# The first two matmuls of a graph kernel: staged fp32 operands taken directly, in place of their rounded copies

## The chip, the cores and the metric

The kernel runs on the 8 cores of one Trainium2 chip. Every core does the same program on its own 16 of 128 graphs. The metric is the device time of the slowest core, in microseconds (us).

## The reference

`x` holds 128 graphs of 64 rows with 512 features, `adj` is one 64x64 0/1 matrix with a full diagonal. Each graph passes through one attention-like layer, a residual add and a layer norm:

```
z_l = einsum('bnd,ed->bne', h, W_lang);  z_g = einsum('bnd,ed->bne', h, W_grav);  v = einsum('bnd,ed->bne', h, W_V)
zn  = z_l / max(norm(z_l), EPS)
A_l = max(einsum('bnd,bmd->bnm', zn, zn), 0) * not_eye
d2  = max(sq + sq' - 2 * einsum('bnd,bmd->bnm', z_g, z_g), 0);  A_g = exp(-d2 / (2 sigma^2)) * not_eye
K   = w_l * row_stochastic(A_l * mask) + (1 - w_l) * row_stochastic(A_g * mask)
out = einsum('bnd,ed->bne', einsum('bnm,bmd->bnd', K, v), W_O)
x   = layernorm(x + out)
```

## The kernel before

A core's 1024 rows are two groups (`g`) of 512 rows. `x` comes in transposed (`xT`), in four chunks (`c`) of 128 features by 512 rows; a weight also has four chunks of 128 by 512. TensorE (PE) multiplies operands of type fp32r, a rounded fp32. To keep precision each operand is split into a rounded part `hi` and the remainder `lo`, and each product is done as three matmuls into one PSUM bank: hi x hi (n = 0), hi x lo (n = 1) and lo x hi (n = 2). ScalarE (ACT) writes `hT_hi` from the staged `xT`; VectorE (DVE) writes the `hi` of W_lang and both `lo` parts.

Each engine has its own program, written out by hand, and semaphores tie them together; nothing is scheduled by a compiler. PE's program begins with `warm_up(3, 15)`: three matmuls of zeros and fifteen of a constant pattern (`ripple`), each 256 columns wide, whose results are never used. Then `z_first` makes z for the language weight, group 0: four accumulators (`j` = 0 to 3, the PSUM banks `ring`), chunk by chunk as the data lands. The first chunk of `xT` and of W_lang is loaded in two halves of 256 columns each, with a semaphore for each half (`first_h_loaded`, `first_w_loaded`), and each half is rounded by itself (`first_h_hi_ready` and `h_hi_ready`; `first_w_hi_ready` and `w_hi_ready`). The accumulators j = 0 and 1 need only the first half of W_lang's columns, 2 and 3 the second half. So chunk 0, n = 0 is four products of 256 columns (j = 0, 1 on the first half of the rows, then on the second half) and two of 512 (j = 2, 3). Chunk 0's n = 1 and n = 2 have four products of 512 columns each. Next comes `z_ahead`, the first chunk for W_grav, whose accumulators lie in the banks `aux`, `cross_T` and `gram`, and then the other chunks.

Later come the Gram matrices (L481), their transposes, c = W_V x W_O (L341), v = h x c (L440) and the output product (L469), and at the end the layer norm of the last tile on DVE, ACT and GpSimd. The DMA queue of SyncE (SP) issues nearly all the loads; before it loads W_V over the staged W_lang it waits for `w_lo_ready`.

Of the kernel before, what the change touches and what calls it, by code (L numbers as in the profile page):

```python
# [13 lines left out]
P = 128  # L14
# [4 lines left out]
def adj_resnorm(nc, x, xT, wT_lang, wT_grav, w_v, wT_o, adj, gate_logit, log_sigma, out):  # L19
    GRAPHS, N, D = x.shape  # L20
    DC = D // P
# [5 lines left out]
    HALVES = (slice(0, HALF), slice(HALF, D))  # L27
# [15 lines left out]
    with ExitStack() as ctx:  # L43
        def sb(name, shape, dt=F32):
            return ctx.enter_context(nc.sbuf_tensor(name, shape, dt))
# [4 lines left out]
        def sem(name):  # L50
            return ctx.enter_context(nc.semaphore(name))
# [12 lines left out]
        stage = [sb(f"stage{i}", [P, DC, D]) for i in range(4)]  # L64
        W_SLOT, XT_SLOT, ROWS_SLOT = (0, 2, 0, 1), (1, 3), (2, 3)
# [61 lines left out]
        stage_loaded = [[sem(f"stage_loaded{i}_{c}") for c in range(DC)] for i in range(4)]  # L127
        first_w_loaded = [sem(f"first_w_loaded{h}") for h in range(2)]
        first_h_loaded = [sem(f"first_h_loaded{h}") for h in range(2)]
        first_w_hi_ready = sem("first_w_hi_ready")  # L130
        first_h_hi_ready = sem("first_h_hi_ready")
        rows_loaded = [sem(f"rows_loaded{g}") for g in range(GROUPS)]
# [55 lines left out]
        def slot_of(job):  # L188

            return job if job < RING else job - len(SPARE)  # L190
# [4 lines left out]
        def bank(name):  # L195

            b = SPARE[name] if name in SPARE else ring[slot_of(JOB[name]) % RING]
            return b[:, 0:HALF] if name[0] in ("v", "out") and len(name) == 4 else b[:, :]
# [24 lines left out]
        @block.sync  # L223
        def _(sp):
            def load(slot, c, src):
                sp.dma_start(stage[slot][:, c, :], src).then_inc(stage_loaded[slot][c], 16)

            for half, cols_ in enumerate(HALVES):
                sp.dma_start(stage[XT_SLOT[0]][:, 0, cols_], xT[0, 0][:, cols_]).then_inc(first_h_loaded[half], 16)
            load(W_SLOT[GRAV], 0, wT_grav[0])  # L230
            for c in range(1, DC):
                load(XT_SLOT[0], c, xT[0, c])
                load(W_SLOT[LANG], c, wT_lang[c])
            for c in range(1, DC):
                load(W_SLOT[GRAV], c, wT_grav[c])
            for c in range(DC):
                load(XT_SLOT[1], c, xT[1, c])
            sp.wait_ge(w_lo_ready[LANG], DC)
            for c in range(DC):
                load(W_SLOT[VAL], c, w_v[c])  # L240
            sp.wait_ge(h_lo_ready[0], DC)
            for c in range(DC):
                load(W_SLOT[OUT], c, wT_o[c])
            sp.wait_ge(w_lo_ready[GRAV], DC)
            sp.dma_start(rows[0][:, :, :], x_rows[0].rearrange("t p d -> p t d")).then_inc(rows_loaded[0], 16)
            for a in range(2):
                sp.dma_start(adj_own[a * N:(a + 1) * N, :], adj).then_inc(small_loaded, 16)
            sp.dma_start(scal[:, 0:1], gate_logit.partition_broadcast(P)).then_inc(small_loaded, 16)
            sp.dma_start(scal[:, 1:2], log_sigma.partition_broadcast(P)).then_inc(small_loaded, 16)
            sp.wait_ge(h_lo_ready[1], DC)  # L250

            sp.dma_start(rows[1][:, :, :], x_rows[1].rearrange("t p d -> p t d")).then_inc(rows_loaded[1], 16)
            for g in range(GROUPS):
                for t in range(TILES):
                    if (g, t) == LAST:
                        continue
                    sp.wait_ge(out_ready[g], t + 1)
                    sp.dma_start(out_rows[g, t], rows[g][:, t, :]).then_inc(out_stored, 16)
            g, t = LAST
            sp.wait_ge(last_ready[1], 1)  # L260
            sp.dma_start(out_rows[g, t][:, HALVES[1]], rows[g][:, t, HALVES[1]]).then_inc(out_stored, 16)
            sp.wait_ge(out_stored, 16 * (GROUPS * TILES + 1))
# [66 lines left out]
        def _(pe):  # L329
# [14 lines left out]
            def warm_up(zero, rippled):  # L344
                zero_weights = nc.const_aps.tensor(0.0, (P, P), F32).bitcast(F32R)
                zero_rows = nc.const_aps.tensor(0.0, (P, 2 * P), F32).bitcast(F32R)
                for _ in range(zero):
                    pe.matmul(gram[:, 0, :, :], zero_weights, zero_rows, start=True, stop=True)
                pe.wait_ge(ripple_ready, 2)
                rows_ = ripple[:, :, :].rearrange("p n s -> p (n s)")  # L350
                for _ in range(rippled):
                    pe.matmul(gram[:, 0, :, :], rows_[:, 0:P], rows_, start=True, stop=True)
# [9 lines left out]
            def z_ahead(g, w):  # L362

                for n in range(3):
                    if n != 1:
                        pe.wait_ge((w_hi_ready if n == 0 else w_lo_ready)[w], 1)
                    for j in range(DC):
                        z_products(g, w, j, 0, (n,))

            def z_first():  # L370

                w, g = LANG, 0
                operands = ((w_hi, hT_hi), (w_hi, hT_lo), (w_lo, hT_hi))

                def product(c, n, j, cols_=slice(0, D), start=False):
                    a, b = operands[n]
                    pe.matmul(bank(("z", g, w, j))[:, cols_], a[w][:, c, j * P:(j + 1) * P], b[g][:, c, cols_],  # L377
                              start=start, stop=False, skip_group_check=j < DC // 2)

                pe.wait_ge(first_w_hi_ready, 1)  # L380
                pe.wait_ge(first_h_hi_ready, 1)
                for j in range(DC // 2):
                    product(0, 0, j, HALVES[0], start=True)
                pe.wait_ge(h_hi_ready[g], 1)
                for j in range(DC // 2):
                    product(0, 0, j, HALVES[1])
                pe.wait_ge(w_hi_ready[w], 1)
                for j in range(DC // 2, DC):
                    product(0, 0, j, start=True)
                for c in range(DC - 1):  # L390
                    for n in range(len(operands)):
                        if (c, n) == (0, 0):
                            continue
                        pe.wait_ge((w_hi_ready[w], h_lo_ready[g], w_lo_ready[w])[n], c + 1)
                        if n == 0:
                            pe.wait_ge(h_hi_ready[g], c + 1)
                        for j in range(DC):
                            product(c, n, j)
                    if c == 0:
                        z_ahead(g, GRAV)  # L400
                c = DC - 1
                pe.wait_ge(w_lo_ready[w], DC)
                pe.wait_ge(h_lo_ready[g], DC)
                for j in range(DC):
                    for n, (a, b) in enumerate(operands):
                        last = pe.matmul(bank(("z", g, w, j)), a[w][:, c, j * P:(j + 1) * P], b[g][:, c, :],  # L406
                                         start=False, stop=(n == 2), skip_group_check=j < DC // 2)
                    last.then_inc(ring_filled, 1)
# [22 lines left out]
            def v_job(name):  # L431

                _, g, t = name[:3]
                tile, cols_ = slice(t * P, (t + 1) * P), columns_of(name)
                take(name)
                for c in range(DC):
                    if JOB[name] == JOB["v", 0, 0]:
                        pe.wait_ge(ring_drained, JOB["c", c] + 1)
                    for n, (a, b) in enumerate(((hT_hi, c_hi), (hT_hi, c_lo), (hT_lo, c_hi))):
                        last = pe.matmul(bank(name), a[g][:, c, tile], b[:, c, cols_],  # L440
                                         start=(c == 0 and n == 0), stop=(c == DC - 1 and n == 2))
                last.then_inc(ring_filled, 1)
# [69 lines left out]
                                     start=True, stop=True)  # L512
                last.then_inc(kT_filled, 1)

            warm_up(3, 15)
            z_first()
            for j in range(DC):
                z_job(0, GRAV, j)
# [504 lines left out]
def build_program(shapes):  # L1023
    nc = bass.Bass("TRN2", target_bir_lowering=False)
    args = [nc.dram_tensor(name, shape, F32, kind="ExternalInput").ap() for name, shape in shapes.items()]
    out = nc.dram_tensor("out", shapes["x"], F32, kind="ExternalOutput").ap()
    adj_resnorm(nc, *args, out)
    return nc
# [32 lines left out]
```

## Time and profile before

| | |
|---|---|
| median of 3 runs | 106.58 us (106.51 to 108.95) |
| profiled execution | 106.77 us, the slowest core's span 105.2 us |
| spans of the 8 cores | 103.9 to 105.2 us |
| PE busy, slowest core | 98.5 us, 94% |
| DVE busy | 70.4 us, 67% |
| ACT busy | 47.0 us, 45% |

The profile is of one execution, and its page of core 3, the slowest. Its span runs from the core's first to its last instruction; the 1.57 us between span and time lie outside. The 108.95 is a disturbed execution, which is not compared with the others.

### The profile page before, as it was taken

How to read it: one execution, taken by the hardware profiler on the slowest of the kernel's cores; microseconds unless marked ns; L12 is line 12 of the kernel's file. 1: busy time of each engine (PE TensorE's matmuls, PEld its weight loads, DVE VectorE, ACT ScalarE, POOL GpSimd, SP SyncE). 2: the span in 40 equal slices, each digit the busy share in tenths (PEclk: the TensorE clock that was granted, in tenths of full speed). 3: DMA queues.
4: the chain of work that ended last, by engine and by line, in shares of the span. 5: the costliest groups of instructions: out<-in, count | busy, mean ns of one | idle time of the engine just before them, and what ended most of it. 6: DMA issues, size and time to landing. Idle time of an engine off the chain costs nothing.

```text
span 105.2 us, 1742 instructions; the slowest of 8 cores (103.9 to 105.2 us)
## 1 busy us (share of the span) xinstructions
PE 98.5 (94%) x483; PEld 83.1 (79%) x483; DVE 70.4 (67%) x150; ACT 47.0 (45%) x92; POOL 17.7 (17%) x55
## 2 busy tenths in 40 slices
PE   5979999999999999999999999999999999999910
PEld 5858888888889888888888798888888888889900
DVE  1066896799770977858448733976468998576970
ACT  2433452987543842222263322722245055846280
POOL 6100002000010000064000000055000505813540
PEclk9999999999999999999999999999999999999998
DMA  0799999999992000000000000000000011161225
GB/s 5 221 231 291 271 288 344 311 313 190 338 317 94 0 0 6 0 0 0 0 0 0 0 0 6 0 3 0 0 0 0 0 45 58 40 228 37 100 100 199
DMA packets 6552, 10.62 MB, mean 101 GB/s; under 512 B 1040, under 2 KB 1808, under 8 KB 6544
## 3 DMA queue, kind: packets, MB, share of 16 engines
q1 hardware_dynamic: 6112, 10.13, 31.9%
q10 hardware_dynamic: 432, 0.39, 1.1%
q8 instruction: 4, 0.07, 0.3%
q14 instruction: 4, 0.03, 0.1%
HBM read 8.42 MB, written 2.10 MB: 100 GB/s over the span
## 4 chain that ended last, share of the span: by engine, by line
PE 90%; DMA 4%; DVE 1%; issue 1%; POOLq 1%; DVEq 0%
PE ring L440 21%; PE ring L358 21%; PE ring L341 10%; PE ring L377 8%; PE gram L481 7%; PE ring L469 6%; PE gram L358 5%; DMA stage<-wT_lang 4%; PE aux L358 3%; PE cross_T L358 3%; PE ring L406 3%; PE aux L502 1%; PE aux L511 1%; PE cross_T L492 1%; POOLq L43 1%
## 5 line engine op out<-in xcount | busy, mean ns | idle before, releaser
L576 ACT ACTIVATE w_hi<-ring 128x512 fp32r<-128x512 f32 (+1 forms) x13 | 7.3, 564 | 15.3 <-PE ring L440 10.2
L754 DVE TENSOR_TENSOR w_lo<-ring,w_hi 128x512 fp32r<-128x512 f32 (+1 forms) x13 | 8.4, 649 | 8.4 <-ACT w_hi L576 8.3
L440 PE MATMUL ring<-w_hi,hT_hi 128*128 128x512 f32 (+1 forms) x36 | 13.3, 369 | 0.0
L440 PE MATMUL ring<-w_lo,hT_hi 128*128 128x512 f32 (+1 forms) x36 | 13.2, 367 | 0.0
L440 PE MATMUL ring<-w_hi,hT_lo 128*128 128x512 f32 (+1 forms) x36 | 13.2, 366 | 0.0
L576 ACT ACTIVATE zT<-ring 128x512 fp32r<-128x512 f32 x12 | 7.2, 598 | 12.4 <-PE ring L358 10.4
L358 PE MATMUL ring<-hT_hi,w_hi 128*128 128x512 f32 x32 | 12.5, 392 | 0.0
L358 PE MATMUL ring<-hT_lo,w_hi 128*128 128x512 f32 x32 | 12.5, 390 | 0.0
L358 PE MATMUL ring<-hT_hi,w_lo 128*128 128x512 f32 x32 | 12.5, 390 | 0.0
L758 DVE TENSOR_TENSOR w_lo<-stage,w_hi 128x512 fp32r<-128x512 f32 x16 | 10.6, 687 | 0.5 <-ACT w_hi L568 0.5
L754 DVE TENSOR_TENSOR zT<-ring,zT 128x512 fp32r<-128x512 f32 x12 | 8.2, 689 | 1.8 <-ACT zT L576 1.7
L481 PEld LDWEIGHTS gram<-zT 128*128 128x128 f32 x64 | 8.1, 191 | 0.7 <-issue 0.4
L568 ACT ACTIVATE w_hi<-stage 128x512 fp32r<-128x512 f32 x12 | 7.2, 627 | 3.0 <-DMA stage<-wT_grav 3.0
L481 PE MATMUL gram<-zT 128*128 128x256 f32 x64 | 8.4, 284 | 0.0
L782 DVE TENSOR_TENSOR half_sym<-gram,cross 64x256 f32<-64x256 f32 x8 | 3.4, 422 | 6.8 <-ACT cross L590 6.7
L440 PEld LDWEIGHTS ring<-w_hi,hT_hi 128*128 128x128 f32 x36 | 6.8, 188 | 1.3
L440 PEld LDWEIGHTS ring<-w_hi,hT_lo 128*128 128x128 f32 x36 | 6.8, 188 | 1.2
L440 PEld LDWEIGHTS ring<-w_lo,hT_hi 128*128 128x128 f32 x36 | 6.8, 188 | 1.2
L358 PEld LDWEIGHTS ring<-hT_hi,w_lo 128*128 128x128 f32 x32 | 6.0, 188 | 1.3
L358 PEld LDWEIGHTS ring<-hT_hi,w_hi 128*128 128x128 f32 x32 | 6.0, 188 | 1.2
L358 PEld LDWEIGHTS ring<-hT_lo,w_hi 128*128 128x128 f32 x32 | 6.0, 188 | 1.2
L341 PE MATMUL ring<-w_hi 128*128 128x512 f32 x16 | 6.3, 394 | 0.0
(142 smaller groups left out, 193.1 us busy)
## 6 DMA issues: line engine op xcount, KB each, us to landing
stage<-x SPq DMA_DIRECT2D x2, 1024.0 KB, 9.4
stage<-xT SPq DMA_DIRECT2D x7, 256.0 KB, 9.4
out<-stage SPq DMA_DIRECT2D x7, 256.0 KB, 2.1
stage<-wT_grav SPq DMA_DIRECT2D x4, 256.0 KB, 8.7
stage<-w_v SPq DMA_DIRECT2D x4, 256.0 KB, 5.4
stage<-wT_o SPq DMA_DIRECT2D x4, 256.0 KB, 7.6
stage<-wT_lang SPq DMA_DIRECT2D x3, 256.0 KB, 7.7
stage<-xT SPq DMA_DIRECT2D x2, 128.0 KB, 3.9
```

What stands on the lines that cost most here:

```text
L341: last = pe.matmul(psum, a, b, start=(n == 1), stop=(n == 3 * len(pairs)))
L358: last = pe.matmul(bank(("z", g, w, j)), a[w][:, c, j * P:(j + 1) * P], b[g][:, c, :], start=(c == 0 and n == 0), stop=(c == DC - 1 and n ...
L377: pe.matmul(bank(("z", g, w, j))[:, cols_], a[w][:, c, j * P:(j + 1) * P], b[g][:, c, cols_], start=start, stop=False, skip_group_check=j ...
L406: last = pe.matmul(bank(("z", g, w, j)), a[w][:, c, j * P:(j + 1) * P], b[g][:, c, :], start=False, stop=(n == 2), skip_group_check=j < DC ...
L440: last = pe.matmul(bank(name), a[g][:, c, tile], b[:, c, cols_], start=(c == 0 and n == 0), stop=(c == DC - 1 and n == 2))
L469: last = pe.matmul(bank(name), a[:, t, :], b[:, t, cols_], start=(n == 0 and not seeded), stop=(n == 2), skip_group_check=seeded)
L481: last = pe.matmul(gram[:, t, :, :], zT[w][:, c, 0, tile], zT[w][:, c, :, tile], start=(t % 2 == 0 and c == 0), stop=False, skip_group_che ...
L568: act.activation(w_hi[w][:, c, :], stage[W_SLOT[w]][:, c, :], ACT.Copy).then_inc(w_hi_ready[w], 1)
L576: act.activation(dst, bank(name), ACT.Copy).then_inc(hi_written, 1)
L754: dve.tensor_tensor(dst, bank(name), hi_part.bitcast(F32), ALU.subtract).then_inc(ring_drained, 1)
L758: dve.tensor_tensor(w_lo[w][:, c, :], stage[W_SLOT[w]][:, c, :], w_hi[w][:, c, :].bitcast(F32), ALU.subtract).then_inc(w_lo_ready[w], 1)
L782: dve.tensor_tensor(half_sym[a * N:(a + 1) * N, :, w, :], own(gram, a, slice(0, TILES), 0), cross[a * N:(a + 1) * N, :, w, :].bitcast(F32) ...
```

## The change

The first two products of `z_first` (j = 0 and 1, n = 0, first half of the rows) no longer take `w_hi` and `hT_hi`. They take the staged halves of W_lang and `xT` themselves, in fp32, and wait only for the two loads. A full fp32 product holds what the three split products hold together. So, for j = 0 and 1, the products n = 1 and n = 2 of chunk 0 skip the first half of the rows and become 256 columns wide. The last direct product raises a new semaphore, which SP awaits before it loads over the staged W_lang. The warm-up loses four of its fifteen `ripple` matmuls.

```diff
@@ sync
             for c in range(DC):
                 load(XT_SLOT[1], c, xT[1, c])
+            sp.wait_ge(first_direct_done, 1)
             sp.wait_ge(w_lo_ready[LANG], DC)
@@ z_first
+                pe.wait_ge(first_w_loaded[0], 16)
+                pe.wait_ge(first_h_loaded[0], 16)
+                for j in range(DC // 2):
+                    last = pe.matmul(bank(("z", g, w, j))[:, HALVES[0]], stage[W_SLOT[w]][:, 0, j * P:(j + 1) * P],
+                                     stage[XT_SLOT[g]][:, 0, HALVES[0]], start=True, stop=False, skip_group_check=True)
+                last.then_inc(first_direct_done, 1)
                 pe.wait_ge(first_w_hi_ready, 1)
                 pe.wait_ge(first_h_hi_ready, 1)
-                for j in range(DC // 2):
-                    product(0, 0, j, HALVES[0], start=True)
@@ z_first, chunks 0 to 2
                         for j in range(DC):
-                            product(c, n, j)
+                            product(c, n, j, HALVES[1] if c == 0 and j < DC // 2 else slice(0, D))
@@ PE's program
-            warm_up(3, 15)
+            warm_up(3, 11)
             z_first()
```

PE's program before, from the last warm-up matmuls to the first of `z_ahead`. `ring0` to `ring3` are the accumulators j = 0 to 3; the semaphores awaited stand in brackets.

```order
L352 MATMUL gram<-ripple 128x256 x14
L377 MATMUL ring0<-hT_hi0,w_hi0 128x256 [waits first_w_hi_ready,first_h_hi_ready]
L377 MATMUL ring1<-hT_hi0,w_hi0 128x256
L377 MATMUL ring0<-hT_hi0,w_hi0 128x256 [waits h_hi_ready0]
L377 MATMUL ring1<-hT_hi0,w_hi0 128x256
L377 MATMUL ring2<-hT_hi0,w_hi0 128x512 [waits w_hi_ready0]
L377 MATMUL ring3<-hT_hi0,w_hi0 128x512
L377 MATMUL ring0<-hT_lo0,w_hi0 128x512 [waits h_lo_ready0]
L377 MATMUL ring1<-hT_lo0,w_hi0 128x512
```

The same place after the change, where the lines have moved by 2 (L379 is the L377 of before), and L385 is new:

```order
L354 MATMUL gram<-ripple 128x256 x10
L385 MATMUL ring0<-stage1,stage0 128x256 [waits first_w_loaded0,first_h_loaded0]
L385 MATMUL ring1<-stage1,stage0 128x256
L379 MATMUL ring0<-hT_hi0,w_hi0 128x256 [waits first_w_hi_ready,first_h_hi_ready,h_hi_ready0]
L379 MATMUL ring1<-hT_hi0,w_hi0 128x256
L379 MATMUL ring2<-hT_hi0,w_hi0 128x512 [waits w_hi_ready0]
L379 MATMUL ring3<-hT_hi0,w_hi0 128x512
L379 MATMUL ring0<-hT_lo0,w_hi0 128x256 [waits h_lo_ready0]
L379 MATMUL ring1<-hT_lo0,w_hi0 128x256
L379 MATMUL ring2<-hT_lo0,w_hi0 128x512
L379 MATMUL ring3<-hT_lo0,w_hi0 128x512
```

Two products take the staged tensors, the wait for the rounding stands behind them, and of the `lo` products those of `ring0` and `ring1` are half as wide. On SP's queue, after the change:

```order
L227 DMA stage2<-wT_grav 128x512 x3
L227 DMA stage3<-xT 128x512 x4
L227 DMA stage0<-w_v 128x512 [waits first_direct_done,w_lo_ready0]
L227 DMA stage0<-w_v 128x512 x3
L227 DMA stage1<-wT_o 128x512 [waits h_lo_ready0]
```

The new wait joins one that stood there.

## Rows read from the trace of the kernel before

**Rows 1.** The page: TensorE's granted clock in 40 slices, and the shares of the chain.

```profile
PEclk9999999999999999999999999999999999999998
...
PE 90%; DMA 4%; DVE 1%; issue 1%; POOLq 1%; DVEq 0%
```

**Rows 2.** Chain that ended last, core 3: start us, us, what.

```profile
1.06 4.25 DMA stage<-wT_lang
...
5.96 0.71 PE ring L377 x4
...
6.72 2.68 PE ring L377 x10
...
12.14 5.44 PE ring L377 x24
...
95.36 1.42 PE ring L440 x12
```

**Rows 3.** Spans of four cores.

```profile
core 0: 104.1 us, clock 0.994
...
core 3: 105.2 us, clock 0.996
core 4: 104.9 us, clock 0.989
core 5: 104.8 us, clock 0.986
```

**Rows 4.** PE in order of time, core 3: start us, us busy, what.

```profile
1.87 3.41 PE L352 MATMUL gram<-ripple 128*128 128x256 f32 x15
...
7.32 1.17 PE L377 MATMUL ring<-hT_lo,w_hi 128*128 128x512 f32 x4
8.33 1.08 PE L377 MATMUL ring<-hT_hi,w_lo 128*128 128x512 f32 x4
9.24 0.40 PE L358 MATMUL aux<-hT_hi,w_hi 128*128 128x512 f32 x1
```

**Rows 5.** ACT, then DVE, in order of time, core 3.

```profile
4.93 0.42 ACT L661 ACTIVATE hT_hi<-stage 128x256 fp32r<-128x256 f32 x1 [1.45 <-DMA stage<-xT]
5.61 0.42 ACT L661 ACTIVATE hT_hi<-stage 128x256 fp32r<-128x256 f32 x1 [0.27 <-DMA stage<-xT]
7.56 0.63 ACT L568 ACTIVATE w_hi<-stage 128x512 fp32r<-128x512 f32 x1 [1.54 <-DMA stage<-wT_grav]
...
5.41 0.29 DVE L918 CAST w_hi<-stage 128x256 fp32r<-128x256 f32 x1 [3.95 <-DMA stage<-wT_lang]
6.28 0.29 DVE L918 CAST w_hi<-stage 128x256 fp32r<-128x256 f32 x1 [0.58 <-DMA stage<-wT_lang]
6.49 0.68 DVE L765 TENSOR_TENSOR hT_lo<-stage,hT_hi 128x512 fp32r<-128x512 f32 x1
7.09 0.68 DVE L758 TENSOR_TENSOR w_lo<-stage,w_hi 128x512 fp32r<-128x512 f32 x1
```

**Rows 6.** PE in order of time, core 4.

```profile
1.88 3.41 PE L352 MATMUL gram<-ripple 128*128 128x256 f32 x15
5.08 1.91 PE L377 MATMUL ring<-hT_hi,w_hi 128*128 128x256 f32 x6
6.79 1.23 PE L377 MATMUL ring<-hT_lo,w_hi 128*128 128x512 f32 x4
...
8.78 0.40 PE L358 MATMUL aux<-hT_hi,w_hi 128*128 128x512 f32 x1
```

**Rows 7.** PE in order of time, core 0.

```profile
1.87 2.87 PE L352 MATMUL gram<-ripple 128*128 128x256 f32 x15
4.58 1.18 PE L377 MATMUL ring<-hT_hi,w_hi 128*128 128x256 f32 x6
...
7.92 0.47 PE L358 MATMUL aux<-hT_hi,w_hi 128*128 128x512 f32 x1 [0.21 <-ACT w_hi L568]
```

**Rows 8.** PE in order of time, core 5.

```profile
5.58 1.47 PE L377 MATMUL ring<-hT_hi,w_hi 128*128 128x256 f32 x6 [0.29 <-DVE w_hi L918]
```

More of the change, by code:

```diff
@@ L129, in adj_resnorm @@
         first_h_loaded = [sem(f"first_h_loaded{h}") for h in range(2)]
+        first_direct_done = sem("first_direct_done")
         first_w_hi_ready = sem("first_w_hi_ready")
```

## The prediction

> **What bounds the kernel now.** I read the chain that ended last first. TensorE has 90% of it [rows 1]. The DMA share, 4%, is one piece at the very start: the wait until 5.31 us for the first half of W_lang. From 5.96 us on the chain stays on PE [rows 2]. So only three kinds of change can move this kernel: less work on PE, an earlier start of its stream, or another clock.
>
> Then I compare cores, since the time is that of the slowest. Take the moment when `z_ahead` begins, the first product into `aux`, and subtract it from the span: 105.2 - 9.24 = 96.0 on core 3, 104.9 - 8.78 = 96.1 on core 4, 104.1 - 7.92 = 96.2 on core 0 [rows 3, 4, 6, 7]. The rest of the program takes the same 96.1 us whether it begins at 7.9 or at 9.2. Nothing behind that point takes back what is gained ahead of it, over a spread of 1.3 us; with this change no core gains more. The question is therefore only: when does each core, and above all the slowest, reach `aux`?
>
> **How core 3 comes to 9.24.** The first W_lang half lands at 5.31, the cast starts at 5.41, takes 0.29, and PE starts at 5.96 [rows 2, 5]. The second half is cast from 6.28, and the two 512-wide products follow at 6.72. VectorE's subtraction for `hT_lo` runs from 6.49 for 0.68 us to 7.17, and PE's n = 1 products start at 7.32 [rows 4, 5]. So up to 7.32 data decide; from there PE does. Four products of n = 1 take 8.33 - 7.32 = 1.01, four of n = 2 take 9.24 - 8.33 = 0.91.
>
> **The clock.** The granted clock is at 9 tenths or more in all slices but the last [rows 1], and still the matmuls of the first microseconds come half as fast. On core 4 fifteen `ripple` matmuls of 256 columns start within 5.08 - 1.88 = 3.20 us, 0.213 each, which is 1.2 GHz, and so do the 2048 columns of n = 0 (6.79 - 5.08 = 1.71 us) [rows 6]. Later 24 products of 512 columns take 5.44 us, 0.227 each, and twelve of 256 take 1.42, 0.118 each: the upper level, 2.4 GHz less a small extra [rows 2]. Core 0 rises before its warm-up ends: the same fifteen take 4.58 - 1.87 = 2.71 us [rows 7]. Core 4 rises only when n = 1 begins, about 7.0. Core 3's warm-up was all low: 3.41 us busy, as on core 4 [rows 4, 6]; its first four products of real data took 0.71 with a wait inside [rows 2], which the low level (4 x 0.213 = 0.85) cannot do, so it rose between them, in the pause or just behind. The rise comes at a different moment on each core, always after a stretch of PE work.
>
> **Part 1: four warm-ups fewer.** At the low level 4 x 0.213 = 0.85 us go, and the warm-up ends about 4.2 in place of 5.08. On core 3 this only makes the pause longer, since its data come at 5.31: worth nothing by itself. On core 4, whose data were there, real work starts 0.85 earlier.
>
> **Part 2: direct products.** On core 3 they start at 5.31 + about 0.1 = 5.4, or 0.56 ahead of 5.96, since the cast and its signal drop out. The trace holds no unrounded fp32 matmul. Lower bound: it streams like the rounded one, 0.118 us at the upper level, 0.213 at the low. Upper bound: it does all the partial products of two split operands, hi and lo each, which is four such matmuls, 0.47 and 0.85. I take the upper end, since the kernel's own way to this precision already takes three of these. Two of them take 0.94 us at the upper level: 5.4 to 6.34. Then come two products of 256 (0.24 us; their `hT_hi` is there at 5.61 + 0.42 = 6.03 [rows 5]) to 6.58, and then PE waits for the second W_lang half as before, until 6.72. So at the upper level the whole price is hidden by the pause, with 0.14 us to spare there and a further 0.1 before `hT_lo` at 7.32. An earlier n = 1 is not to be had: `hT_lo` at 7.17 hangs on the landing and on DVE.
>
> The Trainium skill (FP8 and Floating Point Precision, TensorE Precision Notes) gives true fp32 four passes through the array; by that estimate the sum would be what it is with my upper value.
>
> **Part 3: narrower products.** For j = 0, 1 the products n = 1 and n = 2 fall from 512 to 256 columns. n = 2 becomes 2 x 0.118 + 2 x 0.227 = 0.69 in place of 0.91. n = 1 had 0.10 more than n = 2 behind its wait; with the same extra it takes 0.79 in place of 1.01. `w_lo` is there at 7.09 + 0.68 = 7.77, before n = 1 would end at 8.11, and `w_hi` of W_grav at 7.56 + 0.63 = 8.19, before 8.80 [rows 5]. So core 3 reaches `aux` at 7.32 + 0.79 + 0.69 = 8.80: 0.44 us earlier.
>
> **Part 4: SP's new wait.** Behind it stand the loads of W_V and W_O, and all later ones. It asks for a PE product that ends by about 8 us at worst, and SP already waited there for the fourth `w_lo` of W_lang, which DVE writes after three more chunks have landed. Cost nothing; if that cover were gone, the W_V loads would wait for chunk 0 alone.
>
> **The other cores.** They must not take over as slowest. Core 4: direct products begin about 4.2 at the low level, up to the rise at 7.0 it does 2.8 x 1200 = 3360 of the columns ahead of `aux` (direct 2048, then 1536 and twice 1536, 6656 in all), and the other 3300 take 1.5 us: 8.5, a span of 104.6. Core 5 had its data like core 3 (start at 5.58, after a wait [rows 8]) but took part of n = 0 low. From 5.0 to a rise about 6.2 it does 1440 columns, then 5216 at 2200 per us take 2.4: 8.6, a span of 104.7. Core 3 has 105.2 - 0.44 = 104.8. All three lie together, and the slowest gains 0.4 us: 106.77 - 0.4 = 106.4 for the profiled execution. The median before lies 0.2 under that execution, so the forecast is 106.2 us.
>
> **Rivals.** (A) *The rise comes late, slower.* Mechanism: a core with late data has worked without a break up to 5.07 so far; now PE stands from 4.2 to 5.4 on core 3, 1.2 us in place of 0.9, and has done less before. If the clock then rises later, the direct products are the worst ones to run at the low level: two take 1.71 us. Point of decision: core 3 must do 6656 columns from 5.4. With a rise at time r it reaches `aux` at r + (6656 - 1200(r - 5.4))/2200; this is 9.24 for r = 7.3. Rise before 7.3, gain; after it, loss. If it stayed low throughout chunk 0 the end would be 5.4 + 6656/1200 = 10.95, 1.7 us late. Taking the middle between these, r = 9.1, `aux` begins at about 10.1 and the time is 107.4. For it: the time is the worst of eight rises, and core 4 did rise only about 7.0 with the longer warm-up. Against: core 4 rose in spite of it, the new products fill PE without pauses, and the three times before differ little apart from the disturbed one, so late rises were rare. The Trainium skill (TensorE: Matmul & The Clock Gate, What's actually happening) says that the default state is the throttled one and that activity releases it; less activity ahead of the data is what this rival needs, and by that rule its time holds. Core 0 against core 4, the same work and another rise, agrees that the moment isn't the program's alone.
>
> (B) *The gain stays on cores that don't matter.* If the slowest core is, like core 5, one that runs the direct products low and then rises in time, it gives up in them what the `lo` products save: about 0.1 us. Time 106.5. For it: three cores lie within 0.4 us of the slowest. Against: core 3's gain is the DVE chain's, which the clock doesn't touch.
>
> (C) *The change doesn't do what it says*, and the direct products stream like rounded ones: core 3 is the same (it waits for `hT_lo` anyway), cores 4 and 5 gain up to 1.2 us more. Time 106.1, within the forecast.
>
> **Numbers.** Forecast with (C) 0.55, for 105.9 to 106.4; (B) 0.18, for 106.4 to 106.7; (A) 0.27, 106.7 to 108.3. The range 105.9 to 107.6 leaves out the late third of (A) and a little below. 2%, about what a measurement of this kernel tells from no change, is 2.1 us: no case reaches 104.4, and only the far end of (A), or a second cost with it, reaches 108.7. Faster 0.01, same 0.95, slower 0.04.
>
> **What the next profile would show.** Right: on a late-data core L385 starts some 0.1 us after the first half lands, its two products end by about 6.4, the 512-wide products still wait for the second half, n = 1 plus n = 2 take 1.5 in place of 1.9 us, and span less start of `aux` is still 96.1. Wrong: direct products of 0.85 us or more each, n = 1 at half rate, or a slowest core whose `aux` comes after 9.3. A price of the direct product above 0.59 us at the upper level would push n = 1 beyond 7.32 and eat the gain.

## The result, and the profile after

The changed kernel takes 108.06 us (median of 4, 108.03 to 108.36) against 106.57 (median of 4 with the one added since; 106.51 to 108.95). The ratio is 1.0141, with an interval of 1.0121 to 1.0162: 1.5 us slower, where 0.4 us faster was forecast, and outside the range. Executions in which the granted clock of some cores fell to about 0.82, at 116 us and more, are left out of every comparison, and the ratios also leave out those more than 1.5% above the fastest of the same kernel (with the kernel before, the late ones counted further down).

The page and the chain first, of core 0, now the slowest.

```profile
PEclk9999999999999999999999999999999999999998
...
PE 91%; DMA 4%; DVE 1%; issue 1%; POOLq 1%; DVEq 0%
```

```profile
1.06 3.73 DMA stage<-wT_lang
...
5.04 2.05 PE ring L385 x4
7.09 3.60 PE ring L379 x12
...
13.40 5.44 PE ring L379 x24
```

The chain has the shape of [rows 1, 2]: a landing, 4.79 in place of 5.31 and so half a microsecond earlier, then PE without a break. The loss lies between. From 5.04 to 10.69 PE works off chunk 0 in this chain, where it took from 5.96 to 9.40 before. Later work has not changed: 24 products take 5.44 us in both [rows 2]. The granted clock reads 9 tenths or more here too.

The spans of the cores [rows 3]:

```profile
core 0: 106.5 us, clock 0.997
...
core 3: 104.3 us, clock 0.995
core 4: 104.4 us, clock 0.989
core 5: 106.2 us, clock 0.992
```

Six of eight cores end at 105.1 or earlier, two far behind. PE's rows of core 0, start and busy time, which answer to [rows 4], show what is different:

```profile
1.87 2.55 PE L354 MATMUL gram<-ripple 128*128 128x256 f32 x11
5.04 2.05 PE L385 MATMUL ring<-stage 128*128 128x256 f32 x4 [0.62 <-DMA stage<-wT_lang]
6.53 1.84 PE L379 MATMUL ring<-hT_hi,w_hi 128*128 128x256 f32 x4
8.17 1.48 PE L379 MATMUL ring<-hT_lo,w_hi 128*128 128x256 f32 x4
9.45 1.24 PE L379 MATMUL ring<-hT_hi,w_lo 128*128 128x256 f32 x4
10.52 0.39 PE L360 MATMUL aux<-hT_hi,w_hi 128*128 128x512 f32 x1
```

Here a busy time holds the drain of the last product, so I take distances between starts. The warm-up ends at 4.2. The first direct product starts at 5.04. A product is two records in this view, four for both; taken one by one, the last three start 0.427 us apart (5.60, 6.03, 6.45), so a product takes 0.85 us. (The first record of each row here starts early, so 5.04 to 6.53 is shorter than the 1.71 us that both take.) The n = 1 products take 9.45 - 8.17 = 1.28 for 1536 columns, which is 1.2 GHz, and n = 2 takes 10.52 - 9.45 = 1.07, low until its last product. The clock rises only about 10.3.

ACT and DVE on core 0 [rows 5] clear the landings of blame: the data were earlier than in [rows 5].

```profile
4.37 0.42 ACT L667 ACTIVATE hT_hi<-stage 128x256 fp32r<-128x256 f32 x1 [0.89 <-DMA stage<-xT]
```

```profile
4.89 0.29 DVE L924 CAST w_hi<-stage 128x256 fp32r<-128x256 f32 x1 [3.43 <-DMA stage<-wT_lang]
5.35 0.29 DVE L924 CAST w_hi<-stage 128x256 fp32r<-128x256 f32 x1 [0.16 <-DMA stage<-wT_lang]
5.69 0.69 DVE L771 TENSOR_TENSOR hT_lo<-stage,hT_hi 128x512 fp32r<-128x512 f32 x1
```

`hT_lo` was there at 5.69 + 0.69 = 6.38, 1.8 us before PE could use it. The second late core, 5, rose at about 8.7, as its n = 1 and n = 2 show (0.77 and 0.70):

```profile
5.55 2.04 PE L385 MATMUL ring<-stage 128*128 128x256 f32 x4 [1.13 <-DMA stage<-wT_lang]
7.04 1.84 PE L379 MATMUL ring<-hT_hi,w_hi 128*128 128x256 f32 x4
8.68 0.94 PE L379 MATMUL ring<-hT_lo,w_hi 128*128 128x256 f32 x4
9.45 0.86 PE L379 MATMUL ring<-hT_hi,w_lo 128*128 128x256 f32 x4
10.15 0.39 PE L360 MATMUL aux<-hT_hi,w_hi 128*128 128x512 f32 x1
```

Cores 4 and 3 stand against them [rows 6, 7]:

```profile
4.26 2.05 PE L385 MATMUL ring<-stage 128*128 128x256 f32 x4
...
7.02 0.87 PE L379 MATMUL ring<-hT_lo,w_hi 128*128 128x256 f32 x4
...
8.42 0.44 PE L360 MATMUL aux<-hT_hi,w_hi 128*128 128x512 f32 x1
```

```profile
4.20 1.03 PE L385 MATMUL ring<-stage 128*128 128x256 f32 x4
5.04 0.95 PE L379 MATMUL ring<-hT_hi,w_hi 128*128 128x256 f32 x4
5.88 0.94 PE L379 MATMUL ring<-hT_lo,w_hi 128*128 128x256 f32 x4
6.66 0.87 PE L379 MATMUL ring<-hT_hi,w_lo 128*128 128x256 f32 x4
8.10 0.47 PE L360 MATMUL aux<-hT_hi,w_hi 128*128 128x512 f32 x1 [0.58 <-ACT w_hi L574]
```

Core 4 rose about 6.6 (its last product of n = 0 starts 0.26 us behind the one before it, not 0.43), against 7.0 before, and reaches `aux` at 8.42, against 8.78. Core 3 had its data and the high level at 4.20: both direct products take 0.84 us, 0.42 each, and n = 1 takes 6.66 - 5.88 = 0.78. Then it waits for W_grav until 8.10. The latest core that rose early is core 1, with a span of 105.1 us; its direct products start at 4.22, without a pause, but then it waits for the second half of W_lang:

```profile
7.07 0.70 PE L379 MATMUL ring<-hT_hi,w_hi 128*128 128x512 f32 x2 [1.09 <-DVE w_hi L924]
...
9.14 0.39 PE L360 MATMUL aux<-hT_hi,w_hi 128*128 128x512 f32 x1
```

### The profile page after: what moved, and what is told of

Read it like the earlier page. It is cut to its first block, busy times and chain, and to the rows that moved or that the text cites. A ratio compares the mean times of both kernels' runs of the same rounds, so it can differ in the third digit from the quotient of the medians.

```text
span 106.5 us, 1741 instructions; the slowest of 8 cores (104.2 to 106.5 us)
## 1 busy us (share of the span) xinstructions
PE 99.9 (94%) x481; PEld 84.4 (79%) x481; DVE 70.4 (66%) x150; ACT 46.9 (44%) x92; POOL 17.8 (17%) x55
## 3 DMA queue, kind: packets, MB, share of 16 engines
HBM read 8.42 MB, written 2.10 MB: 99 GB/s over the span
## 4 chain that ended last, share of the span: by engine, by line
PE 91%; DMA 4%; DVE 1%; issue 1%; POOLq 1%; DVEq 0%
PE ring L446 21%; PE ring L360 21%; PE ring L343 10%; PE ring L379 8%; PE gram L487 7%; PE ring L475 6%; PE gram L360 5%; DMA stage<-wT_lang 4%; PE cross_T L360 3%; PE aux L360 3%; PE ring L412 3%; PE ring L385 2%; PE aux L508 1%; PE aux L517 1%; PE cross_T L498 1%
```

## Experiments

Two theories at first. **A**: the shorter warm-up lets the clock rise late on some core. **P**: the direct products are too dear whatever stands before them.

### The warm-up back: direct_w15

```diff
-            warm_up(3, 11)
+            warm_up(3, 15)
```

> The changed kernel with the old warm-up, 15 ripple matmuls in place of 11. Theory A (the shorter warm-up lets the clock rise late on some core): with the warm-up back, PE is busy to 5.07 on every core, no core is at the low level beyond about 7.3 us, the slowest core begins aux at 8.7 to 9.0 and the time is 106.1 to 106.4, below the 106.57 of before. Theory P (the direct fp32 products are too dear whatever comes before them): the warm-up only adds 0.85 us ahead of them on cores whose data were there, so the time stays at 108.0 or more.

106.66 us, ratio 0.9995 (0.9976 to 1.0014). P falls: with the direct products in, the loss is gone. A's time was 106.1 to 106.4, so the gain is missing as well. Its slowest core, 5:

```profile
1.87 3.41 PE L354 MATMUL gram<-ripple 128*128 128x256 f32 x15
5.42 1.80 PE L385 MATMUL ring<-stage 128*128 128x256 f32 x4
6.87 1.05 PE L379 MATMUL ring<-hT_hi,w_hi 128*128 128x256 f32 x4
7.76 0.86 PE L379 MATMUL ring<-hT_lo,w_hi 128*128 128x256 f32 x4
8.46 0.85 PE L379 MATMUL ring<-hT_hi,w_lo 128*128 128x256 f32 x4
9.15 0.39 PE L360 MATMUL aux<-hT_hi,w_hi 128*128 128x512 f32 x1
```

The warm-up runs into 5.28 with its drain, and the direct products start at 5.42. Their four records start at 5.42, 5.98, 6.41 and 6.84, so three of the four ran at the low level, the rise comes about 6.8, and then all goes at the high level: 0.70 for n = 1 and 0.69 for n = 2. From 5.42 on PE does not wait. `aux` is reached at 9.15.

### The short warm-up alone: before_w11

```diff
-            warm_up(3, 15)
+            warm_up(3, 11)
```

(on the kernel before, without anything else of the change)

> The kernel before, with 11 ripple matmuls in place of 15 and nothing else changed: no direct product, no narrower product. Theory A: the loss is here too, 107.6 to 108.2, with one or two cores still at 1.2 GHz beyond 8 us and aux on them after 10. Theory P: no change, 106.5 to 106.7.

107.97 to 109.32, median 108.10, ratio 1.0155 (1.0072 to 1.0239): the whole loss, with no direct product in the program. Cores 0, 3 and 6 have spans of 106.4 to 106.5, the others 103.8 to 104.7. Cores 3 and 4 had nearly the same wait and differ in the rise:

```profile
5.38 2.14 PE L377 MATMUL ring<-hT_hi,w_hi 128*128 128x256 f32 x6 [0.96 <-DVE w_hi L918]
7.32 1.91 PE L377 MATMUL ring<-hT_lo,w_hi 128*128 128x512 f32 x4
9.03 1.57 PE L377 MATMUL ring<-hT_hi,w_lo 128*128 128x512 f32 x4
10.43 0.40 PE L358 MATMUL aux<-hT_hi,w_hi 128*128 128x512 f32 x1
```

```profile
5.45 1.33 PE L377 MATMUL ring<-hT_hi,w_hi 128*128 128x256 f32 x6 [1.03 <-DVE w_hi L918]
6.64 1.16 PE L377 MATMUL ring<-hT_lo,w_hi 128*128 128x512 f32 x4
...
8.57 0.39 PE L358 MATMUL aux<-hT_hi,w_hi 128*128 128x512 f32 x1
```

Core 3 takes 9.03 - 7.32 = 1.71 us for the 2048 columns of n = 1, the low level; core 4 needs 1.00 for the same, the high one. That separates their `aux` by 1.86 us.

### Longer warm-ups: direct_w19, before_w19

The same edit with 19, on the changed kernel and on the one before.

> The changed kernel with 19 ripple matmuls: PE is kept busy to about 5.9 at the low level, beyond the landing of the first halves on all cores. Theory A: no late rise, but the direct products start up to 0.5 us later on the late cores and the time gives back most of the gain, 106.4 to 106.8. Theory P: 108.0 or more.

> The kernel before with 19 ripple matmuls in place of 15. Theory A: PE's pause ahead of the first product is gone on nearly all cores, the slowest core's aux begins at 9.2 to 9.3 as before, 106.5 to 106.7, and executions with a late rise get rarer. Theory P says nothing here beyond no change.

One execution of direct_w19 counts: 107.08 us, with the latest `aux` at 9.52 after a start of the direct products at 5.93, 0.3 above the range named. The two of before_w19 took 106.70 us and, 0.1 above what was expected, 106.82, with the latest `aux` at 9.16. No core of either rose late. Where PE has no pause left to hide them, the direct products can only cost: chunk 0 is 6144 columns of rounded work before the change (three times 2048) and the worth of 6656 after it, 512 more, which is 0.23 us at the upper level and 0.43 at the low one. Single executions of two kernels are little to go by, but the 0.36 us between the two latest `aux` lies there.

### The price of the direct products taken away: cheap_w15, cheap_w11

```diff
-                    last = pe.matmul(bank(("z", g, w, j))[:, HALVES[0]], stage[W_SLOT[w]][:, 0, j * P:(j + 1) * P],
-                                     stage[XT_SLOT[g]][:, 0, HALVES[0]], start=True, ...
+                    last = pe.matmul(bank(("z", g, w, j))[:, HALVES[0]], rows_[:, 0:P],
+                                     rows_, start=True, ...
```

(`rows_` is the rounded `ripple`; once with a warm-up of 15, once with 11.)

> direct_w15 with the price of the direct products taken away: the two direct products are replaced by two rounded products of the same width (ripple by ripple, into the same accumulators, behind the same waits), so the hi and lo terms of the first half of the rows of chunk 0 are left out for j = 0 and 1. Theory D (the four passes of the direct products, 0.85 us each at the low level, eat on cores that are still low then what the narrower products save): the two cost 1.3 us less at the low level, the slowest core begins aux at 8.7 to 8.8, and the time is 106.0 to 106.2. Theory E (with the full warm-up something else holds the slowest core, a landing or the subtraction for hT_lo): no change against direct_w15, 106.5 to 106.7.

> The same with the short warm-up of 11: the changed kernel without the price of fp32, and with the same terms left out. If the late rise alone makes the loss, it stays in large part: PE does the remaining columns ahead of aux at the low level on the late core, 107.3 to 107.7, between 106.6 and the 108.1 of the changed kernel; the difference to 108.1 is the price of the direct products. If the direct products are what delays the rise, it falls to 106.1.

On the chip of this job the granted clock fell to 0.81 in a stretch between 10 and 40 us (in the profile of cheap_w15, core 1: 1.00 up to 15 us, 0.85 from 15 to 20, 0.81 from 20 to 30, 0.95 from 30 to 35, then 1.00), and all times are 2 to 2.5 us longer (109.09 for the kernel before). cheap_w15: 108.73, ratio 0.9972 (0.9956 to 0.9988). cheap_w11: 109.87, ratio 1.0069 (1.0044 to 1.0094). In the first 10 us it was 1.00, so the rows can be read; core 0 of cheap_w11:

```profile
5.27 0.76 PE L386 MATMUL ring<-ripple 128*128 128x256 f32 x2 [0.85 <-DMA stage<-wT_lang]
6.05 1.62 PE L379 MATMUL ring<-hT_hi,w_hi 128*128 128x256 f32 x4
7.47 1.48 PE L379 MATMUL ring<-hT_lo,w_hi 128*128 128x256 f32 x4
8.75 1.48 PE L379 MATMUL ring<-hT_hi,w_lo 128*128 128x256 f32 x4
10.03 0.51 PE L360 MATMUL aux<-hT_hi,w_hi 128*128 128x512 f32 x1
```

Even without any four-pass product the core stays low: n = 1 and n = 2 take 1.28 each, until 10.03. So the direct products are not needed for the late rise. They add to its price: core 0 of the changed kernel started 0.23 earlier and reached `aux` 0.49 later.

### Halfway: direct_w13

> The changed kernel with 13 ripple matmuls, halfway. Theory A: a share of the executions has a late core (107.5 to 108.2) and a share has none (106.2 to 106.5), so the times fall in two groups, or the median lies between. If the loss went in proportion with the matmuls taken away, all executions would lie at about 107.3.

On the same chip: median 109.14, ratio 1.0006 (0.9981 to 1.0032), and the profile has no late core (latest `aux` 8.93). So the loss does not go in proportion; two more matmuls were enough for most executions there. The two groups are there in the spans: seven of nine executions have no core above 107.7 us, two have one, at 108.1 and 108.6. On this chip a slowest core above 107.8 us stands in 5 of 5 executions of cheap_w11, in 2 of 9 of direct_w13, in 4 of 29 of the kernel before, and in none of 11 of cheap_w15.

### One direct product: one_direct_w15

```diff
-                for j in range(DC // 2):
+                for j in range(1):
                     last = pe.matmul(bank(("z", g, w, j))[:, HALVES[0]], stage[W_SLOT[w]][:, 0, j * P:(j + 1) * P],
...
                 pe.wait_ge(first_h_hi_ready, 1)
+                product(0, 0, 1, HALVES[0], start=True)
...
-                            product(c, n, j, HALVES[1] if c == 0 and j < DC // 2 else slice(0, D))
+                            product(c, n, j, HALVES[1] if c == 0 and j < 1 else slice(0, D))
```

> A candidate: full warm-up of 15, but only j = 0 takes the direct product; j = 1 keeps its rounded one and its full-width lo products. It adds 768 columns and saves 512 on PE. Cores whose subtraction for hT_lo is last gain 0.22 us, cores still low give back 0.2 in place of 0.4: slowest aux at 8.9 to 9.0, 106.3 to 106.5, against 106.6 for direct_w15 and for the kernel before. If the slowest core is decided by something else, no change.

On the same chip: 108.89 us, ratio 0.9992 (0.9976 to 1.0007), no change that can be told.

### The repeats

> direct_w15 a second time, beside the next two on one chip. Its ratio to the kernel before was 0.9995 (0.9976 to 1.0014), and its slowest core (core 5) ran all but the end of its direct products at the low level. If theory D holds it is the same again, 0.999 to 1.001, and the slowest core by the start of aux is one that ran its direct products low.

> cheap_w15 a second time (the direct products replaced by rounded ones of the same width, the hi and lo terms of the first half of the rows of chunk 0 left out for j = 0 and 1). The first time its latest aux was 8.55 us, but on a chip that throttled all kernels from 10 to 37 us, so the core with the latest aux was not surely the slowest. On a chip without that throttling theory D wants a ratio of 0.995 to 0.996 (0.4 to 0.5 us), theory E 1.000.

> The candidate with one direct product, a second time for the same reason. By the sum it lies between: 0.22 us gained on cores that are early at the high level, 0.2 given back on low ones while they start 0.5 earlier. 0.997 to 0.999.

> The kernel before, with its fifteen ripple matmuls replaced by fifteen of zeros (operands of zeros for both). If PE's work as such makes the clock rise, whatever the data, nothing changes: 106.5 to 106.7, rises between 4 and 7 us. If only work on nonzero data counts, the rises come late on most cores and the time is above 107.5.

Only two times of these four kernels count, both of cheap_w15_again: 106.18 us, and 108.04 with one core at 106.5, which is a late one. No ratio can be given, and theories D and E are not told apart here. The rows before 10 us can be read. direct_w15_again has its latest `aux` at 9.11, on core 3, which ran its direct products low, and one_direct_w15_again at 9.07. zeros_w15 has its latest `aux` at 9.19 and no late rise; its core 5:

```profile
5.07 1.30 PE L377 MATMUL ring<-hT_hi,w_hi 128*128 128x256 f32 x6
6.21 1.09 PE L377 MATMUL ring<-hT_lo,w_hi 128*128 128x512 f32 x4
7.13 1.09 PE L377 MATMUL ring<-hT_hi,w_lo 128*128 128x512 f32 x4
```

With fifteen matmuls of zeros, 2048 columns take 6.21 - 5.07 = 1.14 us and then 0.92, so the clock rose about 5.4, behind the first real product. On core 4 it rose ahead of any real product: the last two matmuls of zeros start 0.154 us apart, at 4.64 and 4.80, where those before them are 0.213 apart. Zeros can bring the clock up as well. How often they fail to is open: only two cores of its executions can be counted, and one of them had a span of 106.5. A third job put the three kernels on one chip:

> cheap_w15 on one chip with direct_w15 and one_direct_w15, in the hope of undisturbed executions (the kernel is that of cheap_w15: the hi and lo terms of the first half of the rows of chunk 0 are left out for j = 0 and 1). Theory D: 0.4 us below the kernel before, ratio 0.996. Theory E: 1.000.

> direct_w15 beside it. Theory D: ratio 0.999 to 1.001, so 0.4 us above cheap_w15_third. Theory E: the two are the same.

> one_direct_w15 beside them. By the sum between the two, ratio 0.997 to 0.999; if it is not below 1 beyond its interval, the direct product is worth nothing here in either form.

| | median us | ratio | interval |
|---|---|---|---|
| cheap_w15_third | 106.59 | 0.9984 | 0.9945 to 1.0023 |
| direct_w15_third | 106.64 | 0.9954 | 0.9920 to 0.9989 |
| one_direct_w15_third | 106.72 | 0.9972 | 0.9943 to 1.0000 |

Theory D's 0.4 us between the first two is not there; the difference is 0.05 us, as E has it, though the first cheap_w15, at 0.9972, lay between the two theories. direct_w15_third lies below the kernel before by more than its interval, which no expectation had; the next section comes back to it. Core 7 of cheap_w15_third, with `aux` at 8.96 its slowest, shows one wait that can take over when the direct products are cheap (PE, then ACT):

```profile
6.52 0.86 PE L379 MATMUL ring<-hT_hi,w_lo 128*128 128x256 f32 x4
8.96 0.47 PE L360 MATMUL aux<-hT_hi,w_hi 128*128 128x512 f32 x1 [1.57 <-ACT w_hi L575]
```

```profile
8.19 0.63 ACT L575 ACTIVATE w_hi<-stage 128x512 fp32r<-128x512 f32 x1 [3.38 <-DMA stage<-wT_grav]
```

PE stands still for 1.57 us and waits for the rounding of W_grav, whose first chunk landed about 8.1. It had reached the end of chunk 0 near 7.4.

### Is the late rise in the kernel before too?

The kernel before had no steady time in that third job: 106.58 to 107.17 in nine executions, 107.95 to 108.84 in nineteen, at the same mean clock.

> The kernel before with 17 ripple matmuls, PE busy to 5.5 us. In the last job the kernel before itself fell in two groups, 106.6 to 107.2 and 107.9 to 108.8, at the same mean clock. If the upper group is the late rise of the clock, as in the changed kernel, the longer warm-up all but removes it: times of 106.5 to 106.9 and a slowest aux at 9.2 to 9.3. If it is something else (a landing, the chip), before_w17 has both groups in the same shares as the kernel before beside it.

> The kernel before, unchanged, run as its own kernel beside before_w17 for its profile and its times. If its profile falls in the upper group, the slowest core is to show products at 0.427 us per 512 columns beyond 7.3 us and aux after 10; if in the lower, aux at about 9.2. Ratio to itself 1.000.

No time of either can be compared, and neither profile shows a late rise (latest `aux` 8.95 and 8.72), so the expectation for before_w17 stays untested. What is left is a count over all executions of this study. I call a core late if its mean granted clock was 0.98 or more and its span was 105.9 us or more, about 1 us above the common one:

| kernel | late cores | of |
|---|---|---|
| before (15 ripple matmuls) | 41 | 450 |
| of these, beside before_w11 and before_w19 | 2 | 102 |
| of these, in the third job | 29 | 228 |
| before_w11 | 12 | 32 |
| changed kernel (11) | 8 | 32 |
| before_w17 and before_w19 | 0 | 46 |
| direct_w15 | 1 | 168 |
| one_direct_w15 | 1 | 112 |
| cheap_w15 | 4 | 120 |
| direct_w19 | 0 | 30 |

That a late core is one whose clock rose late is shown by rows for the changed kernel (cores 0 and 5), before_w11 and cheap_w11; for the kernel before it is argued from the count, since no profile caught one. The kernels have to be compared on one chip, since 29 of the 41 come from one job. Then this stands: on the same chip, 11 in place of 15 ripple matmuls has 12 late cores of 32 against 2 of 102. That 17 or 19 do better than 15 is not shown: beside those runs the kernel before was late on 6 cores of 162, so 0 of 46 can be chance.

The rows say more about the pause. The three profiles with 11 ripple matmuls (the changed kernel, before_w11 and cheap_w11) hold 24 cores, whose warm-up ends at 4.2 us on all. On twelve of them the next product starts at 4.79 or earlier, and none rises later than 7.3. On the other twelve it starts at 4.90 or later, and eight of them rise between 8.7 and 10.3. So the late rise was seen only behind a pause of 0.7 us or more, and not behind each.

The third job keeps 15 ripple matmuls in all its kernels and changes the pause. The kernel before waits for the cast; direct_w15, one_direct_w15 and cheap_w15 start PE at the landing, up to 0.4 us sooner (0.55 us from the start of the cast to the product on core 3 of the kernel before, 0.14 on core 5 of the changed kernel). Late executions were 19 of 28 for the kernel before, and 1 of 10, 1 of 12 and 2 of 11 for the others. Taken over all executions of that job, late ones included, the medians are 108.25 us for the kernel before and 106.64 for direct_w15. The ratios in the table above leave the late ones of the kernel before out, so this gain doesn't show in them. That the shorter pause is its cause is argued, since the three also share the narrower `lo` products and SP's new wait.

Among executions without a late core, and with every core at a mean granted clock of 0.98 or more, the medians are 106.70 for the kernel before (22), 106.63 for direct_w15 (16), 106.72 for one_direct_w15 (11) and 106.50 for cheap_w15 (10). Of direct_w15's 17 executions at that clock one had a late core, of the kernel before 22 of 44 (19 of these 22 in the third job).

## Why the prediction was wrong

**What bounds, and the constant of 96.1 us: right.** Span less start of `aux` is 106.5 - 10.52 = 96.0, 106.2 - 10.15 = 96.0, 104.4 - 8.42 = 96.0. It held at 10.5, outside the spread from which it was read. One core broke it slightly: core 7 with 104.8 - 8.43 = 96.4, where the next W_lang chunk landed late and PE waited at 11.46.

**Part 1, four warm-ups fewer: the step that failed.** "Worth nothing by itself" on a core with late data was wrong. before_w11, which has this step alone, is 1.0155: it costs 1.5 us, the whole loss. In the forecast I carried the moments of the rise over from the profile before, as if a core's rise came whenever it came. They also depend on what PE has done until then. The step took work away ahead of the pause and made the pause longer at once; on core 3 of before_w11, whose data came late, PE then ran at the low level until about 10.

**Part 2, the direct products: right in price, off in the start.** 0.85 us each at the low level, 0.42 at the high one, against upper bounds of 0.85 and 0.47. They start 0.25 us behind the landing (core 0: 4.79 and 5.04), where 0.1 was forecast, so of the 0.56 us to be gained ahead of them some 0.4 is left. The Trainium skill (FP8 and Floating Point Precision, TensorE Precision Notes) counts four passes for true fp32; the trace agrees, with 0.85 us against 0.213 for a rounded product of 256 columns on the same level.

**Part 3, the narrower products: right.** 0.78 and 0.70 us, against 0.79 and 0.69. **Part 4: right**, SP's wait is not in the chain that ended last.

**The other cores and rival B: the sum was too good even without the late rise.** With the full warm-up the change gives 0.1 us (106.63 against 106.70, no more than can be told), not 0.4. The slowest core is then one that runs the direct products low and rises in time, as B had it, at 106.5. I had this core type at spans of 104.6 and 104.7 and took them for no threat; direct_w15 has them at 105.0 and 105.1. Part of that is the four matmuls put back, since core 4 cannot start at 4.2 then. But the changed kernel, where it did start so and came to 104.4, had core 1 at 105.1: it waits 1.09 us for the cast of the second half of W_lang, until 7.07. The forecast took the landings of four cores in one profile for those of the next.

**Rival A is what came**, with its mechanism, and so did all three signs of being wrong that the prediction named. Its formula, redone, has its point of no gain at r = 7.2, not 7.3. It gives core 0's `aux` with r = 10.3 and a start at 5.04: 10.3 + (6656 - 1200 x 5.26)/2200 = 10.46, measured 10.52. Its size was too small: I took the middle of r between 7.3 and the end, 107.4 us, but the time is that of the worst of eight cores, and the worst of eight does not lie in the middle. Its chance was too small by far. All four executions of the changed kernel had at least one late core. "Late rises were rare" rested on the times 106.58, 106.51 and 106.77. The 108.95 beside them I had set aside as disturbed. Whether it was a late rise isn't known, but executions at 108 us at full mean clock turned out to belong to the kernel before: 3 of 16 outside the third job, 19 of 28 in it. A value 2% above the rest that the argument doesn't explain would have been worth a rival's higher chance.

The Trainium skill (TensorE: Matmul & The Clock Gate, What's actually happening) says that activity releases the throttled default. The runs agree: on one chip 12 cores of 32 were late with 11 ripple matmuls, and 2 of 102 with 15.

**What stays open.** Why one core rises in the pause and another, with the same work and nearly the same pause, about 10 (cores 4 and 3 of before_w11), is not settled here; only that less work with a longer pause makes the second more frequent. Which of the two matters more was not taken apart with the warm-up of 11. Why one chip had so many more late rises of the kernel before is open as well.

## What to carry to other kernels

Warm-up matmuls are not filler to be shortened once real work can start earlier: judge them by the core whose data come last, because its pause is what they have to bridge. When the time is the worst of eight cores, a mishap of one core in four is met in nearly every execution, so a small saving on each core doesn't pay for a large loss on one. Keep the direct products only with the full warm-up: that version equals the kernel before at its best, and side by side on one chip it had one late execution in 10 where the kernel before had 19 in 28.

## What the runs showed of the hardware

A matmul on unrounded fp32 of 256 columns appears as two records and takes 0.85 us at 1.2 GHz and 0.42 at 2.4 GHz. The granted clock stood at 9 tenths or more while PE worked at half rate for 5 us (core 0 of the changed kernel), so the spacing of equal matmuls has to be read, not that line. With the same program the rise came at 4.0 us on core 0 of the kernel before and at 7.0 on core 4. Matmuls of zeros, too, brought the clock up, at about 4.7 us on core 4 of zeros_w15. One chip ran at a granted clock of 0.81 from 20 to 25 us in each profile taken on it, and every kernel was 2 to 2.5 us slower there.
